# Routing the second feed-forward batch by batch inside retention's program

### Which function is being tuned?

```python
def ffn(x):                                   # x: (8, 512, 128), taken as 4096 tokens
    probs = softmax(x @ gate_W)               # 8 experts
    rw, sel = top_k(probs, 2)
    rw = rw / rw.sum(-1, keepdims=True)
    # experts 0-3: gelu MLP 128 -> 512 -> 128
    # experts 4-7: KAN, layernorm, 8 tanh bases, 1024 -> 256, layernorm, 8 bases, 2048 -> 128
    return sum over the two chosen experts of rw * expert(x)

def attn(X):                                  # each batch by itself, S = 512
    for i in range(2):
        Xn = layernorm(X) * w + b
        Q, K, V = heads of Xn @ WQ, Xn @ WK, Xn @ WV     # 8 heads of 16, Q and K rotated
        Y = groupnorm(((Q @ K.T) * decay) @ V)
        Y = silu(Xn @ WG) * Y @ WO + X
        X = silu(layernorm(Y) @ ffn_w1 + b1) @ ffn_w2 + b2 + Y
    return X

x = x + 0.5 * ffn(layernorm(x))
x = x + attn(layernorm(x))
x = x + 0.5 * ffn(layernorm(x))
```

### Which lines change?

The block of `route_again` is gone. A new class `Pieces` does the same routing for one batch (4 chunks) at a time, inside retention's own program. With s the step in which a batch's second layer is put into `x_all`, the piece of that batch has its statistics taken in step s, is normalised, turned and multiplied by the gate in s+1, has its exponents and its choice of experts in s+2, its counts and slots in s+3, and its 8 scatters in s+4. The scan over all chunks is replaced by a running count (`next`), four additions per batch. Turned chunks, logits and counts share one PSUM bank (5), which the second layer's group statistics and one wide product use too, so TensorE waits for that bank in new places. The loop over steps is longer by three. The lists for the experts and the last scatter follow the last piece. `choose` has the same operations as before on tiles an eighth as long, and what is cut from it below is of that kind.

```diff
+        class Pieces(Routing):
...
+            def ask(self, dve, p):
+
+                at = self.at(p)
+                for c in range(self.m * p, self.m * (p + 1)):
+                    last = nc.vector.bn_stats(self.stats[:, c], x_all[:, c])
+                own_step(dve, last)
...
+                nc.vector.tensor_scalar(self.var_eps[:, 0, at], self.mean_var[:, at, 1], EPS, None, ALU.add
+                                        ).then_inc(self.var_asked, 1)
+
+            def normalise(self, dve, p):
+                at = self.at(p)
+                ve, rs = self.var_eps[:, 1, at], self.rstd[:, 0, at]
+                dve.wait_ge(self.rstd_given, p + 1)
+                if p >= 4:
+                    dve.wait_ge(self.a_turned, self.groups * (p - 3))
+                for c in range(self.m):
+                    n = self.m * p + c
+                    last = nc.vector.tensor_scalar(self.a_tok[:, p % 4, c], x_all[:, n], self.mean_var[:, n, 0:1],
+                                                   self.rstd[:, 0, n:n + 1], ALU.subtract, ALU.mult)
+                    if c % 4 == 3:
+                        last.then_inc(self.a_ready, 1)
+
+                own_step(dve, nc.vector.tensor_tensor(ve, self.mean_var[:, at, 1], rs, ALU.mult))
+                own_step(dve, nc.vector.tensor_tensor(ve, ve, rs, ALU.mult))
+                nc.vector.tensor_scalar(ve, ve, EPS, None, ALU.add).then_inc(self.var2_asked, 1)
+
+            def shift(self, dve, p):
...
+                dve.wait_ge(self.logits_done, self.groups * (p + 1))
+                own_step(dve, nc.vector.tensor_reduce(self.top[:, at], self.logit(), AX_X, ALU.max))
+                nc.vector.tensor_tensor(self.probs[:, at], self.logit(),
+                                        self.top[:, at].unsqueeze(2).to_broadcast([P, self.m, 8]), ALU.subtract
...
+            def choose(self, dve, p):
...
+                dve.wait_ge(self.exp_done, p + 1)
...
+                for j, of in enumerate((probs, rest)):
+                    step(reduce(best[:, j], of, AX_X, ALU.max))
+                    step(tt(equal, of, best[:, j].unsqueeze(2).to_broadcast(wide), ALU.is_equal))
...
+                tt(self.mask[:, at], chosen[:, 0], chosen[:, 1], ALU.add).then_inc(self.mask_ready, 1)
...
+                step(ts(factor, factor, 1.0, None, ALU.add))
+
+            def put_in_place(self, dve, p):
+                def step(ins):
+                    own_step(dve, ins)
+
+                at = self.at(p)
+                tt = nc.vector.tensor_tensor
+                each = self.each().rearrange("p (c e) -> p c e", e=8)
+                dve.wait_ge(self.counted, p + 1)
+                for c in range(self.m):
+                    n = self.m * p + c
+                    step(tt(self.next[:, n + 1], self.next[:, n], each[:, c], ALU.add))
+                step(tt(self.place[:, at], self.within().rearrange("p (c e) -> p c e", e=8), self.next[:, at], ALU.add))
+                step(tt(self.placed[:, :, at], self.chosen[:, :, at],
+                        self.place[:, at].unsqueeze(1).to_broadcast([P, 2, self.m, 8]), ALU.mult))
+                step(nc.vector.tensor_reduce(self.place_sum[:, :, at], self.placed[:, :, at], AX_X, ALU.add))
+                nc.vector.tensor_copy(slot[:, :, at], self.place_sum[:, :, at]).then_inc(self.is_placed, 1)
+                if p >= 2:
+                    dve.wait_ge(self.rows_sent[p % 2], 16 * 2 * self.m * (p // 2))
+                for j in range(2):
+                    tt(self.rowbuf[:, p % 2, j], self.a_tok[:, p % 4],
+                       self.factor[:, j, at].unsqueeze(2).to_broadcast([P, self.m, P]), ALU.mult
+                       ).then_inc(self.rows_ready, 1)
+
+            def end_lists(self, dve):
+                own_step(dve, nc.vector.tensor_tensor(self.counts[:], self.next[:, NCH], col("row_base", 0, 8), ALU.subtract))
+                self.lists(dve, self.counts[:], self.pad_ready)
...
+            def turn(self, pe, g):
...
+                pe.wait_ge(self.a_ready, g + 1)
+                for c in range(4):
+                    last = nc.tensor.transpose(self.turned(g)[:, c * P:(c + 1) * P], self.a_tok[:, p % 4, 4 * k + c], ident[:])
+                last.then_inc(self.a_turned, 1)
+
+            def logits(self, pe, g):
+                k = g % self.groups
+                pe.wait_ge(self.a_t_ready, g + 1)
+                for c in range(4):
+                    last = nc.tensor.matmul(self.logit()[:, 4 * k + c], self.a_t[:, g % 2, c * P:(c + 1) * P],
+                                            col("gate", 0, 8), start=True, stop=True)
+                last.then_inc(self.logits_done, 1)
+
+            def count_rows(self, pe, p):
+                pe.wait_ge(self.mask_ready, p + 1)
+                flat = self.mask[:, self.at(p)].rearrange("p c e -> p (c e)")
+                nc.tensor.matmul(self.within(), before[:], flat, start=True, stop=True)
+                nc.tensor.matmul(self.each(), ones[:], flat, start=True, stop=True).then_inc(self.counted, 1)
...
+            def send(self, pool, p, j):
+
+                pool.wait_ge(self.is_placed, p + 1)
+                pool.wait_ge(self.rows_ready, 2 * p + j + 1)
+                for c in range(self.m):
+                    n = self.m * p + c
+                    scatter(rows_d[:], slot[:, j, n:n + 1], self.rowbuf[:, p % 2, j, c].bitcast(U32)
+                            ).then_inc(self.rows_sent[p % 2], 16)
+
+            def end_sends(self, pool):
+                pool.wait_ge(self.pad_ready, 1)
+                scatter(rows_d[:], self.pad_slot[0:32, 0:1], self.zeros[0:32].bitcast(U32)).then_inc(self.rows_sent[0], 16)
+                pool.wait_ge(self.rows_sent[0], 16 * (NCH + 1))
+                pool.wait_ge(self.rows_sent[1], 16 * NCH)
...
-        def route_again(f):
-            with ExitStack() as tmp:
-                routing = Routing(f, tmp)
...
+                routing = Pieces(1, tmp, 4, (5,), 5, 5)
...
+                def put_step(m):
+
+                    return last_of(m) + 1
+
+                def piece(s):
+
+                    return next((m for m in range(NB) if put_step(m) == s), None)
+
+                def pieces_to(s):
+                    return count(lambda m: put_step(m) <= s, NB)
+
                 def in_turn():
 
-                    for n in range(-1, JOBS + 2):
+                    for n in range(-1, put_step(NB - 1) + 5):
                         yield of_job(n), of_job(n - 1), of_job(n - 2), of_job(n + 1), n
...
@@ -1539,24 +1783,32 @@
                                 get_results(0)
                             if f == 0:
                                 pool.wait_ge(r_in, 16 * R_ARRAYS)
+                            if piece(n - 4) is not None:
+                                routing.send(pool, piece(n - 4), 0)
                             if f is not None:
                                 decay_queries(f)
                             if b is not None:
                                 add_b2(b)
                                 power(SECOND, n2_asked, b + 1, n2_rstd)
-                            if a is not None and layer(a) == 0:
-                                power(BEFORE, before_asked, batch(a) + 1, before_rstd)
+                            if piece(n - 4) is not None:
+                                routing.send(pool, piece(n - 4), 1)
+                            if piece(n - 1) is not None:
+                                routing.power2(pool, piece(n - 1))
                             if a is not None and layer(a):
                                 power(FIRST, n1_asked, a + 1, n1_rstd)
                             if e is not None and layer(e) == NL - 1:
                                 put(e)
                             if a is not None and layer(a) == 0:
+                                power(BEFORE, before_asked, batch(a) + 1, before_rstd)
                                 power(FIRST, n1_asked, a + 1, n1_rstd)
+                            if piece(n) is not None:
+                                routing.power(pool, piece(n))
                             if n == -1:
                                 get_results(1)
                             for m in due(n + 2):
                                 get_results(m)
                         pool.wait_ge(x_put, NB)
+                        routing.end_sends(pool)
...
@@ -1731,9 +1983,13 @@
                                 for s in range(2):
                                     nc.vector.memset(v_pair[s][:], 0.0).then_inc(pairs_cleared, 1)
                                 rotate_weights()
+                                routing.start(dve)
                                 add_results(0)
                             if b is not None:
                                 group_inverse(b)
+                            if piece(n - 1) is not None:
+                                routing.normalise(dve, piece(n - 1))
+                            if b is not None:
```

(181 more changed lines are left out.)

25 lines of the change are left out of this document (10 added, 15 removed).

### Where does the old version spend its time?

How to read it: one execution, slowest core, us unless ns; L and a number is a source line. 1 busy time by engine, 2 the same in 40 slices (tenths; PEclk the granted TensorE clock), 3 DMA queues, 4 the chain that set the end, 5 groups by cost and what they waited for, 6 DMA issues and landing times. The chain is left out here.

```text
span 2199.3 us, 25913 instructions
## 1 busy us (share of the span) xinstructions
PE 1683.6 (77%) x9632; PEld 929.4 (42%) x9632; DVE 1627.9 (74%) x2773; ACT 1355.5 (62%) x1647; POOL 1223.6 (56%) x708
## 2 busy tenths in 40 slices
PE   3336899999999955999999974018999999999820
PEld 3223444444444413666666653004444444444300
DVE  4934899999999856777777746216999999999722
ACT  2115899999999941444444421026999999998810
POOL 2674587777776424333332112764677787776246
PEclk9767999999999977999999985559999999999965
DMA  3444233344432221000000000133343333343112
GB/s 157 164 181 172 86 97 113 102 134 134 129 107 95 67 86 53 11 11 11 11 11 1 1 1 0 49 115 114 101 130 103 128 98 110 104 130 101 68 43 76
DMA packets 51583, 187.22 MB, mean 85 GB/s; under 512 B 10593, under 2 KB 12161, under 8 KB 44674
## 3 DMA queue, kind: packets, MB, share of 16 engines
q0 software_dynamic: 42912, 156.31, 22.3%
q1 hardware_dynamic: 8546, 29.26, 3.4%
HBM read 144.60 MB, written 40.93 MB: 84 GB/s over the span
## 5 line engine op out<-in xcount | busy, mean ns | idle before, releaser
L1119 PE MATMUL psum<-basis_h_a,w_a 128*128 128x512 f16 x1140 | 322.3, 385 | 28.0 <-DVE basis_l_a L881 27.3
L1119 PE MATMUL psum<-basis_h_b,w_b 128*128 128x512 f16 x1140 | 321.2, 384 | 27.9 <-DVE basis_l_b L881 27.2
L881 DVE TENSOR_TENSOR basis_l_b<-tbuf_b,basis_h_b 128x1024 f16<-128x1024 f32 (+1 forms) x220 | 254.0, 1162 | 0.0
L881 DVE TENSOR_TENSOR basis_l_a<-tbuf_a,basis_h_a 128x1024 f16<-128x1024 f32 (+1 forms) x220 | 253.8, 1161 | 0.0
L209 POOL DMA_INDIRECT mw_a<-mw_d,w_row x38 | 218.1, 5740 | 27.1 <-PE psum L1119 19.3
L209 POOL DMA_INDIRECT mw_b<-mw_d,w_row x38 | 217.9, 5734 | 27.3 <-PE psum L1119 19.5
L876 DVE CAST basis_h_b<-tbuf_b 128x1024 f16<-128x1024 f32 (+1 forms) x220 | 144.9, 659 | 117.9 <-ACT tbuf_b L1000 96.5
L1000 ACT ACTIVATE tbuf_b<-tbuf_b 128x1024 f32<-128x1024 f32 (+1 forms) x200 | 204.2, 1021 | 6.3
L1000 ACT ACTIVATE tbuf_a<-tbuf_a 128x1024 f32<-128x1024 f32 (+1 forms) x200 | 204.2, 1021 | 6.3
L876 DVE CAST basis_h_a<-tbuf_a 128x1024 f16<-128x1024 f32 (+1 forms) x220 | 144.8, 658 | 72.0 <-ACT tbuf_a L1000 50.7
L213 POOL DMA_INDIRECT rows_d<-route_rowbuf,slot x128 | 140.6, 1098 | 89.4 <-DVE route_rowbuf L372 51.0
(11 more groups left out here) (298 smaller groups left out, 3758.0 us busy)
## 6 DMA issues: line engine op xcount, KB each, us to landing
w_raw<-in_w SPq DMA_DIRECT2D x8, 1024.0 KB, 11.5
w_d<-w_hl SPq DMA_DIRECT2D x8, 512.0 KB, 4.9
w_d<-w_hl SPq DMA_DIRECT2D x4, 1024.0 KB, 6.0
x_all<-in_x SPq DMA_DIRECT2D x1, 2048.0 KB, 7.8
mw_raw<-in_mw SPq DMA_DIRECT2D x2, 1024.0 KB, 14.7
rows_d<-route_rowbuf,slot POOLq DMA_INDIRECT x128
mw_d<-mw_hl SPq DMA_DIRECT2D x2, 1024.0 KB, 5.0
out<-x_all SPq DMA_DIRECT2D x8, 256.0 KB, 2.1
```

Source lines behind the costliest of these rows:

```text
L881: nc.vector.tensor_tensor(basis_l[:, q % RB, at], tbuf[:, q % RT, at], basis_h[:, q % RB, at], ALU.subtract).then_inc(dve_low, 1)
L1119: last = nc.tensor.matmul(out, w(b), part(x, b), start=(start and n == 0), stop=(stop and n == 2))
```

### What were the times without the change?

| | |
|---|---|
| timed runs, median | 2207.9 us |
| profiled execution, its own time | 2202.12 us |
| profiled execution, its span | 2199.3 us |
| mean granted TensorE clock | 0.895 |
| TensorE matmul busy | 1683.6 us (77%) |
| VectorE busy | 1627.9 us (74%) |
| ScalarE busy | 1355.5 us (62%) |
| GpSimd busy | 1223.6 us (56%) |

### What happened to the run time?

Change in run time: -2.9%.

The kernel with the change takes 2139.91 us (median of 4 runs, 2137.34 to 2143.99). The kernel before, on the same chip, takes 2204.66 us. The ratio is 0.9711, with a 95% interval of 0.9684 to 0.9737, so the change is faster by 64.8 us. The profiled execution has a span of 2138.2 us, against 2199.3 us before, with a mean granted clock of 0.91.

A forecast was written before the change was run, and what follows sets the result against it. TensorE was taken to bound retention's full stretch, and no engine `route_again` for long. From 2207.9 us, 91 us go with the block less its tail and 32 us come in retention: 2149 us, range 2120 to 2186 us.

The forecast's parts named there:

- The block removed: `route_again` behind retention: 62 us of VectorE steps plus 79 us of GpSimd scatters go, less the tail, 91 us net.
- tail of 50 us: Behind retention: the last batch's chain of 36 us, then remaining scatters and their landing, 14 us.
- From the last put to the last slots: Last batch's chain behind retention: 36 us, mostly small operations, with pieces 5 and 6 between on in-order VectorE.
- 9 scatters and their landing: End of the tail on GpSimd: scatters of piece 7 and the padding, 1.2 us apart, 14 us with landing.
- The price in retention: Retention gets about 32 us longer: about 25 us of VectorE's work shows, TensorE's additions and waits add some 7 us.
- 7 us for TensorE: In retention: 64 logit products of at most 0.35 us among TensorE's additions, plus new shared-bank waits, some 7 us.
- About six pieces in the full stretch: Retention's full stretch on VectorE: about six pieces at some 10.6 us each, 63 us of work, about half hidden.
- the row of 0.16 us: Profile row taken as the size of a piece's small VectorE operations, about 8 us of its 10.6 us.
- the put behind the scatters: Retention: VectorE waits for the put behind four scatters; 8 us in each of 12 steps, 2213 us; slower, chance 0.03.

### Why was the prediction right, and where it was off?

**The main cause.** The change hides most of the routing behind retention's jobs. Before, retention had ended when the routing began, and 144.7 us passed from the last put to the last scatter. Now seven of the eight batches are normalised and five are chosen, counted and their rows put in order before retention ends, and 48.0 us pass: 96.7 us less. With the same pieces, but all of them behind retention's last job, the kernel took 2186.45 us against 2200.74 us before, a gain of 14.3 us where the change gains 64.8 us and takes 2139.91 us. So 46 to 50 us come from working beside retention, and not from working batch by batch.

**The block removed.** The prediction took away 141 us and put back a tail of 50 us, the last batch's chain and nine more scatters, for a net of 91 us. Measured from the last put's start to the last scatter's, 144.7 us became 48.0 us, a net of 96.7 us. The term held, a little short: its 141 us begin 9.4 us behind the last put's start and end 5.7 us behind the last scatter's. Inside the tail two estimates missed, and they cancelled. From the last put to the last slots 36 us were estimated, and it took 30.8 us. Behind the slots 9 scatters and their landing were to take 14 us; but 14 scatters were still to be issued, and the last of them started 17.3 us behind the slots and had some 2.2 us to its landing, the median of all scatters. GpSimd's queue of scatters sets the end of the tail: the 25 of the last three batches and the padding went out without a stop in 31.2 us, and they could not begin before the sixth batch's rows were ready, 16.9 us behind the last put's start. That the tail of 50 us came out right is luck.

**The price in retention.** The prediction let retention grow by 32 us: 63 us of VectorE work, half of it in idle time, 25 us showing, and 7 us for TensorE. The full stretch, from the first to the last reciprocal of the group spreads (one in each of the 16 jobs), grew by 21.0 us. In the last ten of its 15 steps VectorE took on 45.5 us of work, not 63 us, and these steps grew by 22.2 us, so 51% of the work went into idle time. That half of it fits held. "About six pieces in the full stretch" is the term that was mis-sized: only five pieces are normalised and chosen and four placed there, and the others' parts fall behind the last reciprocal. A piece itself keeps VectorE busy for 9.8 us (mean of all eight), where 10.6 us had been counted; the row of 0.16 us that was taken for a small operation is one of 2 elements in each partition, and those of 32 elements took 0.19 us. And part of the growth is no work of the pieces, which the prediction had no term for: three more steps with a mean granted clock of 0.94 or 0.95, about 4 us as an estimate from one step that took 30.3 us at a clock of 0.94 and 29.0 us at 1.00 with the same work; and 2.8 us in two steps where VectorE's update of the state took 1.72 us and not 0.35 us beside GpSimd's put.

**Two engines, not one.** The prediction charged the growth mainly to VectorE and gave TensorE 7 us. The runs show that the engines take turns. With the ranking on VectorE done three times for five pieces, 24 us of work made retention 25.8 us longer, all in the steps that hold a choice. With TensorE's turns and logits done three times for five pieces, 15 us of passes made it 18.1 us longer, 15.2 us of it in the five steps that hold them. In ten steps TensorE took on 15.1 us of its own. TensorE was busy 257 of 277 us before and had little room to hide its part. Its new waits for the shared bank, also in the 7 us, do not show in the trace; what is new is 6.7 us of waits for VectorE's results of retention. Of the 22.2 us, 13.4 us stand in the five steps with turns and logits and 8.9 us in the five with a choice. Work added to either engine shows in full; no run took work off one of them, so what less work there would give back is not shown.

**GpSimd.** 32 scatters of 1.26 us went into retention's full stretch. With these scatters left out it took 436.8 us and not 438.7 us. GpSimd had room there, since it had waited for the rotated queries, 164.5 us in 14 steps of the kernel before. What the scatters cost is that they push the put onto an instruction of VectorE in two steps, 1.4 us each.

**What was missed.** The prediction named the put behind the scatters as the way to a slower kernel, as a loop of 8 us in each of 12 steps. In the full stretch it never closed: VectorE has no wait for a put there, and one of 1.4 us in the step behind it. It closed once, in the last step, where the eight scatters of the fifth batch stand ahead of the last put: 8.7 us. With the put ahead of them, the stretch from the last reciprocal to the last scatter was 73.6 us and not 82.9 us. This term was in no sum. Nor was the later start of retention, 2.6 us in these two traces, which arises ahead of the experts "a" and whose cause is open. Together with 3.0 us more in the last job they bring the whole loss up to the last put from the 21.0 us of the full stretch to 35.3 us, where 32 us were predicted. So the total of this term came out close by luck, as errors that cancelled. The spans differ by 61.1 us, where 59 us were predicted; the timed medians by 64.8 us.

**The fixed cost of a small operation.** One operation over all 32 chunks (256 elements in each partition) took VectorE 424 ns before; one over 4 chunks (32 elements) takes 192 ns, and eight of them 1.5 us. The Trainium skill, "VectorE: DVE Perf Modes", section "The TRN2 errata — SBUF-src ops pay a fixed extra latency per instruction", gives (N+151)/0.96 ns for an fp32 tensor_tensor of N elements and calls it exact at 512 and 2048; for 256 and 32 that is an estimate of 424 and 191 ns, and the trace agrees. VectorE's busy time in the whole kernel rose by 36 us, 1627.9 to 1664.1 us, with 250 more instructions, 2773 to 3023, as the pieces repeat the small operations for each batch.

### What carries over to other kernels?

A stage of small dependent steps and of a serial queue, here 64 scatters, is worth spreading over the stage before it, even where that stage's bound engine is over 90% busy: here 96.7 of 144.7 us vanished, and the stage before grew by 21.0 us in its full stretch. Price it by what each engine has idle in a step, and check each engine by itself and each kind of step by itself: here extra work on VectorE showed in full in the steps with a choice, and extra work on TensorE in the steps with turns. In an in-order queue, look at the last iteration: the result that starts the tail belongs ahead of work that nobody waits for yet, which was worth 9.3 us of path here. And count what is still queued when the last result comes: here 14 scatters and not 9.

### What did the runs show of the hardware?

- GpSimd's power over 128x4 elements takes 1.0 us, and over 128x32 elements 5.4 us, so it can be split by batch at a cost of about 2.7 us (8 times 1.0 against 5.4).
- A scatter's spacing is 1.26 us (0.96 us and a gap of 0.30 us), whether 64 of them stand alone or VectorE runs beside them; single ones took up to 1.50 us and not 0.96 us.
- An update of the state on VectorE, 128x128 elements, takes 0.35 us. It took 0.78 us where it began beside the last part of GpSimd's put of 128x512 elements, and 1.72 us where the put began 0.3 us behind it. Why was not tried.
- In the ten steps from the 6th reciprocal to the 16th the mean granted clock of TensorE was 0.99 before, 0.98 with the change, and 0.95 in both kernels with more work in the pieces. What sets the dips was not tried.
